# GRU-like recurrence: both tiles' candidate sums of the state in one PSUM column each

**Trace summary.** One profiled execution on the slowest core, in us unless ns is written; L12 is line 12 of the kernel. 1 busy time (PEld: TensorE's weight loads), 2 busy tenths in 40 slices (PEclk: granted clock), 3 DMA queues, 4 the chain that ended last, 5 costly groups with the idle time before them and its releaser, 6 DMA issues.

```text
span 880.9 us, 51393 instructions
## 1 busy us (share of the span) xinstructions
PE 747.0 (85%) x21320; PEld 618.0 (70%) x21320; DVE 577.5 (66%) x3230; ACT 398.9 (45%) x2188; POOL 10.1 (1%) x25
## 2 busy tenths in 40 slices
PE   4888888888888888888888888888888888888887
PEld 3777777777777777777777777777777777777776
DVE  6666666666666666666666666666666666666665
ACT  4444444444444444444444444444444444444444
POOL 4000000000000000000000000000000000000000
PEclk9999999999999999999999999999999999999999
DMA  2000000000000000000000000000000000000000
GB/s 93 4 12 12 12 12 12 0 12 12 12 12 0 12 12 12 12 11 1 12 12 12 12 0 12 12 12 12 10 2 12 12 12 12 0 12 12 12 6 6
DMA packets 10232, 10.28 MB, mean 12 GB/s; under 512 B 1264, under 2 KB 9712, under 8 KB 10224
## 3 DMA queue, kind: packets, MB, share of 16 engines
q1 hardware_dynamic: 9936, 10.10, 3.6%
q10 hardware_dynamic: 288, 0.07, 0.0%
HBM read 5.97 MB, written 4.19 MB: 12 GB/s over the span
## 4 chain that ended last, share of the span: by engine, by line
PE 61%; ACT 17%; DVE 16%; issue 6%; DMA 0%; ACTq 0%; DVEq 0%
PE bank_r L548 30%; PE bank_z L548 18%; DVE highs L404 16%; PE bank_c L559 12%; ACT bank_mix L303 10%; ACT bank_mix L307 7%; DVE tops L333 0%; DMA h_sb<-h 0%; PE bank_c L489 0%; PE bank_z L489 0%; PE bank_r L489 0%; ACT wi L282 0%; DVE powers L340 0%; ACT xsplit L261 0%; DVE shrink L343 0%
## 5 line engine op out<-in xcount | busy, mean ns | idle before, releaser
L548 PEld LDWEIGHTS bank_r<-highs,ws 128*128 128x128 f16 x4096 | 136.6, 96 | 247.6 <-DVE highs L404 247.5
L548 PE MATMUL bank_r<-highs,ws 128*128 128x32 f16 x4096 | 189.4, 181 | 119.0 <-DVE highs L404 119.0
L399 DVE TENSOR_TENSOR_SCAN bank_memory<-reset_row,bank_c 128x48 f32<-128x48 f32 x512 | 134.0, 262 | 175.4 <-ACT reset_row L299 175.4
L404 DVE TENSOR_TENSOR_SCAN highs<-bank_mix,carry 128x48 f16<-128x48 f32 x512 | 131.3, 257 | 120.1 <-ACT bank_mix L307 120.1
L323 ACT ACTIVATE carry<-carry 128x16 f32<-128x16 f32 x512 | 116.0, 226 | 204.2 <-DVE carry L406 198.6
L548 PE MATMUL bank_z<-highs,ws 128*128 128x32 f16 x4096 | 181.5, 180 | 0.0
L299 ACT ACTIVATE reset_row<-bank_r 128x16 f32<-128x16 f32 x512 | 98.5, 192 | 153.4 <-PE bank_r L548 153.4
L451 PE MATMUL bank_z<-ws 128*128 128x384 f16 x512 | 166.4, 325 | 0.0
L548 PEld LDWEIGHTS bank_z<-highs,ws 128*128 128x128 f16 x4096 | 139.1, 95 | 0.0
L303 ACT ACTIVATE bank_mix<-bank_z 128x16 f32<-128x16 f32 x512 | 86.0, 168 | 112.3 <-PE bank_z L548 112.3
L548 PE MATMUL bank_r<-pairs,ws 128*128 128x8 f16 x2048 | 130.4, 169 | 0.0
(11 more groups left out here) (74 smaller groups left out, 683.5 us busy)
## 6 DMA issues: line engine op xcount, KB each, us to landing
X<-x SPq DMA_DIRECT2D x33, 128.0 KB, 2.1
y<-X SPq DMA_DIRECT2D x32, 128.0 KB, 1.7
ws<-w_state SPq DMA_DIRECT2D x2, 384.0 KB, 3.7
wi<-w_input SPq DMA_DIRECT2D x2, 384.0 KB, 5.1
bias<-bias ACTq DMA_DIRECT2D x1, 64.0 KB, 4.2
h_sb<-h ACTq DMA_DIRECT2D x1, 8.0 KB, 3.5
```

The costliest lines, as they stand in the source:

```text
L399: nc.vector.tensor_tensor_scan(memory, reset_row[:, :], memory_sums(par, sg), 0.0, ALU.mult, ALU.add).then_inc(memory_ready, 1)
L404: nc.vector.tensor_tensor_scan(highs[:, new, :], mix_row, carry[:, q, :], 0.0, ALU.mult, ALU.add).then_inc(high_ready, 1)
L548: last = nc.tensor.matmul(to, weights(ws, part, kc, gate, o), moving, start=False, stop=True, skip_group_check=True)
```

**Timings so far.**

| | before |
|---|---|
| median of 3 runs | 882.6 us (882.36 to 882.66) |
| profiled execution, its time | 882.65 us |
| profiled execution, its span | 880.9 us |
| granted TensorE clock | 1.0 of full speed |
| TensorE matmuls busy | 747.0 us (85%), 21320 matmuls |
| VectorE busy | 577.5 us (66%) |
| ScalarE busy | 398.9 us (45%) |
| chain that ended last | PE 61%, ACT 17%, DVE 16%, issue 6% |

**Reference program.**

```python
def step(h, x_t):
    fused = sigmoid(concatenate([x_t, h], axis=-1) @ w_W + w_b)
    hidden_state, output_state = split(fused, 2, axis=-1)
    memory_state = x_t @ wx_W + wx_b + hidden_state * (h @ wh_W + wh_b)
    h_new = output_state * h + (1.0 - output_state) * tanh(memory_state)
    return (h_new, h_new)
_, hs = lax.scan(step, h0, swapaxes(x, 0, 1))
return x + swapaxes(hs, 0, 1)
```

**Modification.** The candidate's sums take two columns instead of three (`MEMORY = 2`): a zero column that holds the state's sum, and the input's column. High and low state are added into the same PSUM column. So the one matmul over both halves becomes two, one with the high half and one with the low half: C has 12 matmuls instead of 8, and a step 36 with the state instead of 32. Fourteen stand ahead of the wait for the low half (before: twelve); of the high x high products of C, the second tile's two come behind the reset gate's last products. The memory's scan reads 32 columns instead of 48. The copy of the high half into `pairs` goes, and a `memset` at the start.

```diff
@@ -37,7 +37,7 @@
     BLOCK = 2 * GROUP
     NB = T // BLOCK
     MIX = 3
-    MEMORY = 3
+    MEMORY = 2
     EXPONENT = 0x7F800000
     LARGEST = 2.0 ** 14
     PER_BOUND = 2.0 ** -8
@@ -68,10 +68,9 @@
 
         h0_sb = sb("h0_sb", [P, G], fp32)
 
-
         carry = sb("carry", [P, 2, MIX * G], fp32)
         highs = sb("highs", [P, 2, MIX * G], fp16)
-        pairs = sb("pairs", [P, 2, HALVES, G], fp16)
+        lows = sb("lows", [P, 2, G], fp16)
         reset_row = sb("reset_row", [P, MEMORY * G], fp32)
         warm = sb("warm", [P, 1], fp32)
 
@@ -154,7 +153,7 @@
             return highs[:, q, MIX - 1::MIX]
 
         def low(q):
-            return pairs[:, q, 1, :]
+            return lows[:, q, :]
 
         def upper(words):
             return words.bitcast(bf16)[:, 1::2]
@@ -262,7 +261,7 @@
                                      ACT.Copy, scale=x_unit[:, 0:1]).then_inc(input_copied[g], 1)
 
             def copy_candidate(par):
-                nc.scalar.activation(bank_c[par][:, 2:HIDDENS:MEMORY], bank_c[par][:, HIDDENS:HIDDENS + GROUP * G], ACT.Copy
+                nc.scalar.activation(bank_c[par][:, 1:HIDDENS:MEMORY], bank_c[par][:, HIDDENS:HIDDENS + GROUP * G], ACT.Copy
                                      ).then_inc(candidate_copied, 1)
 
             act.wait_ge(scales_ready, 1)
@@ -286,7 +285,7 @@
             to_minus_one = act.alloc_register("to_minus_one")
             act.reg_load(to_one, back[0:1, 0:1].bitcast(int32))
             act.reg_load(to_minus_one, back[0:1, 1:2].bitcast(int32))
-            act.wait_ge(rows_filled, 4)
+            act.wait_ge(rows_filled, 3)
             act.wait_ge(candidate_summed, 1)
             copy_candidate(0)
 
@@ -296,7 +295,7 @@
                     new = 1 - q
 
                     act.wait_ge(reset_summed, n * BLOCK + (s + 1))
-                    nc.scalar.activation(reset_row[:, 2::MEMORY], gate_sums(bank_r[par], sg), ACT.Sigmoid, scale=to_one
+                    nc.scalar.activation(reset_row[:, 1::MEMORY], gate_sums(bank_r[par], sg), ACT.Sigmoid, scale=to_one
                                          ).then_inc(memory_operands, 1)
 
                     act.wait_ge(update_summed, n * BLOCK + (s + 1))
@@ -304,7 +303,7 @@
                                          scale=to_minus_one)
 
                     act.wait_ge(memory_ready, n * BLOCK + (s + 1))
-                    nc.scalar.activation(mix_row[:, 1::MIX], memory[:, 2::MEMORY], ACT.Tanh, scale=to_one
+                    nc.scalar.activation(mix_row[:, 1::MIX], memory[:, 1::MEMORY], ACT.Tanh, scale=to_one
                                          ).then_inc(candidate_ready, 1)
 
 
@@ -327,7 +326,6 @@
             nc.vector.memset(mix_row, 0.0).then_inc(rows_filled, 1)
             nc.vector.memset(bank_z[1][:, GROUP * G:], 0.0).then_inc(rows_filled, 1)
             nc.vector.memset(reset_row[:, 0::MEMORY], 0.0).then_inc(rows_filled, 1)
-            nc.vector.memset(reset_row[:, 1::MEMORY], 1.0).then_inc(rows_filled, 1)
 
             def top(column, words, reduced):
                 nc.vector.tensor_reduce(tops[:, column:column + 1], words, AX.X, ALU.max, apply_absolute_value=True
@@ -385,7 +383,6 @@
                 dve.wait_ge(high_weights, KC + kc + 1)
                 low_half(wi, wi32, kc, input_unit)
             dve.wait_ge(high_ready, 1)
-            nc.vector.tensor_copy(pairs[:, 0, 0, :], high(0))
             nc.vector.tensor_tensor(low(0), state(0), high(0), ALU.subtract).then_inc(low_ready, 1)
 
             with dve.Fori(0, T, BLOCK) as t:
@@ -405,9 +402,6 @@
                                                  ALU.mult, ALU.add).then_inc(high_ready, 1)
                     nc.vector.tensor_tensor_scan(carry[:, new, :], mix_row, carry[:, q, :], 0.0,
                                                  ALU.mult, ALU.add).then_inc(carry_ready, 1)
-
-                    dve.wait_ge(high_ready, t + (s + 2))
-                    nc.vector.tensor_copy(pairs[:, new, 0, :], high(new))
                     dve.wait_ge(carry_ready, t + (s + 2))
                     nc.vector.tensor_tensor(low(new), state(new), high(new), ALU.subtract).then_inc(low_ready, 1)
 
@@ -451,9 +445,8 @@
                 nc.tensor.matmul(unread, weights(ws, 0, 0, R, 0), ws[:, 0, 0, 0:unread.shape[1]], start=False, stop=True,
                                  skip_group_check=True)
 
-            def hidden_sums(par, sg, o, halves):
-                v = memory_sums(par, sg).rearrange("p (o b k) -> p o k b", o=KC, k=MEMORY)
-                return v[:, o, 0:halves, :]
+            def hidden_sums(par, sg, o):
+                return memory_sums(par, sg)[:, o * B * MEMORY:(o + 1) * B * MEMORY:MEMORY]
 
             def group_sums(bias_of, par, o):
                 if bias_of == HIDDEN:
@@ -502,7 +495,7 @@
             pe.wait_ge(tops_ready, KC + 1)
             summed_tops(state_bounds, slice(0, 2), True)
             summed_tops(state_bounds[:, 0:1], slice(2, 3), False).then_inc(bounded, 1)
-            pe.wait_ge(rows_filled, 4)
+            pe.wait_ge(rows_filled, 3)
             pe.wait_ge(tops_ready, 2 * KC + 1)
             summed_tops(input_bound, slice(TOP_WI[0], TOP_WI[0] + 1), True)
             summed_tops(input_bound, slice(TOP_WI[1], TOP_WI[1] + 1), False).then_inc(bounded, 1)
@@ -549,24 +542,23 @@
                                                         start=False, stop=True, skip_group_check=True)
                         return last
 
-                    def hidden_products(part, halves):
-
-                        for o in range(KC):
+                    def hidden_products(part, half, tiles=range(KC)):
+                        for o in tiles:
                             for kc in range(KC):
-                                columns = slice(kc * B, (kc + 1) * B)
-                                moving = pairs[:, q, :, columns] if halves == 2 else high(q)[:, columns]
-                                to = hidden_sums(par, sg, o, halves) if halves == 2 else hidden_sums(par, sg, o, 1)[:, 0, :]
-                                last = nc.tensor.matmul(to, weights(ws, part, kc, C, o), moving, start=False, stop=True,
+                                last = nc.tensor.matmul(hidden_sums(par, sg, o), weights(ws, part, kc, C, o),
+                                                        half_columns(half, q, kc), start=False, stop=True,
                                                         skip_group_check=True)
                         return last
 
                     pe.wait_ge(high_ready, t + (s + 1))
                     state_products(R, 1, high)
                     state_products(R, 0, high)
-                    hidden_products(1, 1)
+                    hidden_products(1, high)
+                    hidden_products(0, high, [0])
                     pe.wait_ge(low_ready, t + (s + 1))
                     state_products(R, 0, low).then_inc(reset_summed, 1)
-                    hidden_products(0, 2).then_inc(memory_operands, 1)
+                    hidden_products(0, high, [1])
+                    hidden_products(0, low).then_inc(memory_operands, 1)
                     state_products(Z, 1, high)
                     state_products(Z, 0, high)
                     state_products(Z, 0, low).then_inc(update_summed, 1)
```

**After the run.** The edit cost 1.0% of the run time.

The kernel after the change takes 891.77 us (median of 4 runs, 891.74 to 891.83) beside 882.53 us before (4 runs, 882.36 to 882.66): 9.2 us more, a ratio of 1.0104 with a 95% interval of 1.0091 to 1.0116.

The account below looks back on a forecast made before the run. The prediction took the kernel as a chain of 512 equal steps of 1.68 us, with scan and update gate tied at the tanh. Likeliest growth of 0.04 us a step, 20 us in all, gave 902 us, range 892 to 909.

Parts of the forecast that it names:

- The two extra matmuls ahead of the wait are free: TensorE before the low half: fourteen matmuls instead of twelve end near 402.04, inside the wait until 402.05, at no cost.
- Dropping the copy gains nothing: Low half of the state: starts 0.03 us behind the end of the carry's scan, whatever the copy does; no gain.
- 25 ns for each added matmul: TensorE between low half and update gate's last product: twenty-two matmuls instead of twenty, 2 x 25 ns = 0.05 us later.
- The shorter scan brings nothing once the update gate is later: Memory's scan before the tanh: 16 columns fewer, an estimated 0.03 us less, but it then only waits for the update gate.
- "Perhaps 0.01 us to spare" between the two activations: ScalarE, update gate's sigmoid to tanh: starts 0.11 us apart, of which perhaps 0.01 us could absorb a later sigmoid.
- both ways: Memory's scan, ending at 402.83, and update gate's sigmoid, 0.11 us before the tanh: said to tie at the tanh at 402.87.
- the prediction's own sum: Per step: sigmoid 0.04 to 0.05 us later, perhaps 0.01 us to spare; growth 0.03 to 0.05 us, likeliest 0.04.
- 512 x 0.04 us: Whole kernel: the likeliest growth of 0.04 us a step over 512 steps, given as 20 us more, hence 902 us.
- 0.03 us less a step: Counter-case at the tanh: each step loses the shorter scan's 0.03 us, giving about 868 us.
- The terms of 0.03 to 0.05 us: Each step's forecast growth from the later update gate's sigmoid, likeliest 0.04 us; the stated range was 892 to 909 us.
- The prediction's strongest counter-case: At the tanh: scan alone sets it, update gate has room within 0.11 us; about 868 us; chance of faster 0.07.
- the 0.10 us that it took for the least distance: ScalarE, sigmoid start to tanh start: 0.11 us seen, with perhaps only 0.01 us of it to spare.

**Why the prediction had the right side and missed the size.**

**The main cause of the 9.2 us.** The change puts two more matmuls of 25 ns between the low half of the state and the end of the update gate's products, in each of 512 steps. The gate's sigmoid comes 48 ns later, and the tanh follows the sigmoid on the same engine. Before the change the memory's scan set the tanh, and the sigmoid could come 29 ns later without harm (its room); the rest, 19 ns on the tanh and 16.6 ns on the whole step, is the slowdown: 8.5 us. It was shown by adding matmuls whose results nobody reads behind the low half, just ahead of the update gate's, in the kernel before: with one the time stayed at 882.5 us, with two it was 891.62 us, and the kernel after has 891.77 us.

**The two extra matmuls ahead of the wait are free: right.** TensorE waits for the low half there. Counted from the start of the scan that writes the high half, the first product with the low half is issued at 668 ns before and at 667 ns after; the fourteenth matmul is issued 37 ns before it. At 25 ns each there was space for these two and for no third.

**Dropping the copy gains nothing: right.** The low half waits for the fp32 state, which a scan writes by 403 ns. It starts at 438 ns with the copy and at 437 without.

**25 ns for each added matmul: right.** The weight loads behind the low half start 25 ns apart in both kernels. The Trainium skill, TensorE: Matmul & The Clock Gate, section "Back-to-back issue gap", has a floor of about 25 ns for matmuls of up to 64 columns; the trace agrees, with 25 ns at 8 and at 32 columns.

**The shorter scan brings nothing once the update gate is later: right.** With 48 columns put back into the kernel after, the time was 892.06 us beside 891.77. Its size, forecast at 0.03 us, measured 33 ns, partly by luck: the prediction set a scan of 48 columns beside a subtraction of 16, which is another instruction on other operands.

**"Perhaps 0.01 us to spare" between the two activations: wrong, and this is the step that failed.** The prediction saw both ways meet at the tanh, saw a distance of 0.11 us between sigmoid and tanh, and took nearly all of it for the least distance that ScalarE needs. The least distance of these two that the runs showed is 80 ns: in the kernel after (scan done 94 ns before the tanh) and in the kernel before with two more matmuls (scan done 55 ns before). So the two ways did not tie; the scan came last, and the sigmoid had 109 - 80 = 29 ns of room. With 29 ns in place of 10, the prediction's own sum is 50 - 29 = 21 ns a step or 10.8 us, 893.3 us, 1.5 us over the measured time. The last difference is small: the sigmoid moved by 48 ns and not 50, and the tanh takes 165 ns and not 168.

Two sums were slightly off, without weight for this: 512 x 0.04 us is 20.5 us, which gives 903 us and not 902, and 0.03 us less a step gives 867 and not 868. The terms of 0.03 to 0.05 us span 898 to 908 us; the range went down to 892 without a term for it, so it is to this width and not to the mechanism that the measured time lies only 0.2 us below it.

The kernel before with its memory's scan cut to 32 columns (its last third left out, so that it computes other states) shows the same from the other side: 865.43 us, with the two activations 81 ns apart. The prediction's strongest counter-case was that the scan alone sets the tanh and the update gate has room; it was half true. The room was there, but smaller than the two matmuls.

The prediction gave no pair of activations as the source of the 0.10 us that it took for the least distance. The trace of before has one more close pair, the tanh and the candidate's copy of 128x128:

```profile
401.18 0.17 ACT L307 ACTIVATE bank_mix<-bank_memory 128x16 f32<-128x16 f32 x1
401.28 0.26 ACT L265 ACTIVATE bank_c<-bank_c 128x128 f32<-128x128 f32 x1
```

The same pair in the kernel after:

```profile
405.07 0.17 ACT L306 ACTIVATE bank_mix<-bank_memory 128x16 f32<-128x16 f32 x1
405.14 0.27 ACT L264 ACTIVATE bank_c<-bank_c 128x128 f32<-128x128 f32 x1
```

By the medians of its 64 times it is 96 ns apart before and 63 ns after, so its 0.10 us was no least distance either. A distance seen once says only that the least one is not larger.

The Trainium skill, ScalarE: Activation LUTs, section "What ACT_TABLE_LOAD costs", says that activations back to back overlap by about 93 ns. Sigmoid and tanh overlap by 168 - 80 = 88 ns in the kernel after. With the 168 ns that the sigmoid takes in the trace this gives an estimate of 75 ns from start to start; the runs show 80. By that estimate the room would have been 34 ns, the step 16 ns longer and the time 891 us.

**What to carry to other kernels.**

When two ways meet at an instruction, don't call them tied because both end near it. For each, take the least distance to the instruction from a place where that way surely sets it; the difference to the distance seen is its room. Add cost up to the room and nothing happens; beyond it nearly all of it counts. And a saving on the way that comes last is worth taking only if it isn't paid for on the way with the room: here the scan cut to 32 columns brought 17.2 us in the kernel before, where it had left out sums, and nothing in the kernel after, behind two more matmuls.

**What the runs showed of the hardware that was not expected.**

The sigmoid and the tanh of 128x16 on ScalarE, of 168 and 165 ns, start 80 ns apart in every step of the kernel after, where the tanh's input had been ready for some time. The copy of 128x128 behind the tanh started as close as 63 ns, so 80 ns is not the least for every pair; what sets either distance was not tested. A tanh that was held by the engine took 164 or 165 ns, one that was held by the memory's scan 168 ns. The reset gate's sigmoid took 185 ns when it wrote every second column and 192 ns when it wrote every third; the kernel after with its row of 48 columns back has 192 ns again. So it goes with that row, its spacing or its place, which were not changed apart. The memory's scan started 7 ns sooner by it, which brought nothing here, as the update gate came last. A scan over 16 columns fewer was 33 ns shorter (262 to 229 ns), about 2 ns a column, while the fixed part of 32 columns' scan is more than two thirds of it (229 - 32 x 2.1 = 162 ns, an estimate from these two lengths of the memory's scan alone; the other two scans, of 48 columns, took 229 and 257 ns).
